# A gated graph network kernel: h0 released early, the residual added in token layout, and the state swapped in two halves

### What does this kernel compute?

```python
for _ in range(3):
    a = einsum('nm,bmd->bnd', adj, h)
    av = concatenate([a, a], axis=-1)
    z = sigmoid(lin(av, w3) + lin(h, u3))
    r = sigmoid(lin(av, w4) + lin(h, u3))
    hv = tanh(lin(av, w5) + lin(r * h, u5))
    h = (1 - z) * h + z * hv
out = layernorm(x + h, axis=-1)     # h starts as x
```

### Which lines change?

- `h0` is read by the first step only; it is loaded again for the next iteration in slots 2 and 3, and split for the matmuls in the same place of a slot as every other state.
- The residual is loaded once more in token layout (`x_res`) and added to the state that came back, ahead of the statistics, in slots 1 and 2 of the next iteration. Statistics and normalisation work on `y` in place.
- `turned`, `tok`, `ytok` and the DRAM buffer have the feature half `c` as an outer dimension instead of the innermost. Each half is sent by a DMA of its own and read back by four, in runs of 128 bytes (before: one send, four reads in runs of 256 bytes), with semaphores for each half, and the aggregation of a half waits for that half.
- The stores of `y` are issued a slot later. After the last step the transposed state is added to `x_res` by VectorE straight from PSUM.

```diff
-        turned = [sb(f"turned{s}", [P, GB, NQ, Q, C]) for s in range(STREAMS)]
-        tok = [sb(f"tok{s}", [P, GB, P, C]) for s in range(STREAMS)]
-        ytok = [sb(f"ytok{s}", [P, GB, P, C]) for s in range(STREAMS)]
-        back = [nc.dram_tensor(f"back{s}", (GB, NQ, Q, NQ, Q * C), F32, kind="Internal").ap()
+        turned = [sb(f"turned{s}", [P, C, GB, NQ, Q]) for s in range(STREAMS)]
+        tok = [sb(f"tok{s}", [P, C, GB, P]) for s in range(STREAMS)]
+        ytok = [sb(f"ytok{s}", [P, C, GB, P]) for s in range(STREAMS)]
+        back = [nc.dram_tensor(f"back{s}", (C, GB, NQ, Q, NQ, Q), F32, kind="Internal").ap()
                 for s in range(STREAMS)]
+        x_res = [sb(f"x_res{s}", [P, GB, D]) for s in range(STREAMS)]
         h0 = [sb(f"h0_{s}", [P, C, TOK]) for s in range(STREAMS)]
...
+            def load_x_res(i, s, first):
+                if not first:
+                    sp.wait_ge(y_summed, by_group(i - 1, s))
+                sp.dma_start(x_res[s][:, :, :], x_tok[i * STREAMS + s].rearrange("p (b d) -> p b d", b=GB)
+                             ).then_inc(x_res_in[s], 16)
...
             def swap(q):
                 qi, qk = q
                 s, t = where(qk)
-                sp.wait_ge(turn_done, by_slot(qi, qk, C - 1))
-                sp.dma_start(back[s].rearrange("b i f j e -> (i f) b (j e)"),
-                             turned[s].rearrange("p b j e c -> p b (j e c)")
-                             ).then_inc(sent[s], 16)
-                sp.wait_ge(sent[s], sent_by(qi, t))
                 to, landed = (tok[s], tok_in[s]) if t < T - 1 else (ytok[s], ytok_in[s])
-                for j in range(NQ):
-                    sp.dma_start(to[j * Q:(j + 1) * Q, :, :, :].rearrange("f b (i e) c -> f (b i) (e c)", i=NQ),
-                                 back[s][:, :, :, j, :].rearrange("b i f e -> f (b i) e")
-                                 ).then_inc(landed, 16)
+                for c in range(C):
+                    sp.wait_ge(turn_done, by_slot(qi, qk, c))
+                    sp.dma_start(back[s][c].rearrange("b i f j e -> (i f) b (j e)"),
+                                 turned[s][:, c, :, :, :].rearrange("p b j e -> p b (j e)")
+                                 ).then_inc(sent[s][c], 16)
+                for c in range(C):
+                    sp.wait_ge(sent[s][c], sent_by(qi, t))
+                    for j in range(NQ):
+                        sp.dma_start(to[j * Q:(j + 1) * Q, c, :, :].rearrange("f b (i e) -> f (b i) e", i=NQ),
+                                     back[s][c, :, :, :, j, :].rearrange("b i f e -> f (b i) e")
+                                     ).then_inc(landed[c], 16)
 
             def slot(i, k, first, last):
                 q = before(i, k)
                 if q:
                     swap(q)
-                if k == 0 and not first:
-                    sp.wait_ge(h_done, by_slot(i - 1, SLOTS - 1, C - 1))
-                    load_h0(i, 1)
                 if k < STREAMS and not last:
                     sp.wait_ge(a_done, by_slot(i, k, C - 1))
                     load_x(i + 1, k)
-                if k == 3 and not first:
-                    store_y(i - 1, 0)
-                if k == 4 and not first:
-                    store_y(i - 1, 1)
-                if k == SLOTS - 1 and not last:
-                    sp.wait_ge(h_done, by_slot(i, SLOTS - 2, C - 1))
-                    load_h0(i + 1, 0)
+                if k in (2, 3) and not last:
+                    sp.wait_ge(h_done, by_slot(i, k - 2, C - 1))
+                    load_h0(i + 1, k - 2)
+                if k in (3, 4):
+                    load_x_res(i, k - 3, first)
+                if k in (4, 5) and not first:
+                    store_y(i - 1, k - 4)
...
-                if t == 0:
-                    pe.wait_ge(h0_lo_done, by_group(i, s, C))
-                else:
-                    pe.wait_ge(feat_lo_done, by_fed(i, k - STREAMS, 1))
+                pe.wait_ge(feat_lo_done, by_fed(i, k, C - 1))
...
-            def split_h0(i, s):
-                act.wait_ge(h0_loaded[s], i * 16 + 16)
-                for c in range(C):
-                    nc.scalar.activation(feat[s][:, 0, c, :], h0[s][:, c, :], ACT.Copy).then_inc(h0_hi_done, 1)
+            def feed(i, k, c):
+
+                s, t = where(k)
+                if t == 0:
+                    act.wait_ge(h0_loaded[s], i * 16 + 16)
+                else:
+                    act.wait_ge(h_done, by_slot(i, k - STREAMS, c))
+                nc.scalar.activation(feat[s][:, 0, c, :], h_of(k)[:, c, :], ACT.Copy).then_inc(feat_hi_done, 1)
 
             def slot(i, k, first, last):
                 q = before(i, k)
                 for o in range(C):
                     act.wait_ge(u_done, by_slot(i, k, o))
                     nc.scalar.activation(u[:, o, :], ps_r[:, o, :], ACT.Copy).then_inc(u_copied, 1)
-                    if q and where(q[1])[1] < T - 1:
-                        qs, _ = where(q[1])
-                        act.wait_ge(h_done, by_slot(*q, o))
-                        nc.scalar.activation(feat[qs][:, 0, o, :], h[qs][:, o, :], ACT.Copy
-                                             ).then_inc(feat_hi_done, 1)
+                    if not (last and k == SLOTS - 1):
+                        feed(*after(i, k), o)
                 if q:
...
-                if k == SLOTS - 1 and not last:
-                    split_h0(i + 1, 0)
-                if k == 0:
-                    split_h0(i, 1)
                 tanh(i, k)
...
                 qi, qk = q
-                s, t = where(qk)
+                s, _ = where(qk)
                 dve.wait_ge(step_done, by_slot(qi, qk, c))
-                ins = nc.vector.tensor_tensor(h[s][:, c, :], cand[:, c, :], h_of(qk)[:, c, :], ALU.add)
-                ins.then_inc(last_h if t == T - 1 else h_done, 1)
-
-            def add_x(q, c):
-                qi, qk = q
-                s, _ = where(qk)
-                dve.wait_ge(last_h, by_group(qi, s, C) - (C - 1 - c))
-                nc.vector.tensor_tensor(h[s][:, c, :], h[s][:, c, :], h0[s][:, c, :], ALU.add
+                nc.vector.tensor_tensor(h[s][:, c, :], cand[:, c, :], h_of(qk)[:, c, :], ALU.add
                                         ).then_inc(h_done, 1)
 
             def turn(q, c):
                 qi, qk = q
                 s, t = where(qk)
 
-                if c == 0 and t > 0:
-                    dve.wait_ge(tok_in[s], tok_in_by(qi, t - 1))
-                elif c == 0 and not (isinstance(qi, int) and qi == 0):
-                    dve.wait_ge(ytok_in[s], ytok_in_by(qi - 1))
+                if t > 0:
+                    dve.wait_ge(tok_in[s][c], tok_in_by(qi, t - 1))
+                elif not (isinstance(qi, int) and qi == 0):
+                    dve.wait_ge(ytok_in[s][c], ytok_in_by(qi - 1))
                 dve.wait_ge(h_done, by_slot(qi, qk, c))
-                nc.vector.transpose(turned[s][:, :, :, :, c].rearrange("p b j e -> p (b j) e"),
+                nc.vector.transpose(turned[s][:, c, :, :, :].rearrange("p b j e -> p (b j) e"),
                                     h[s][:, c, :].rearrange("p (n f) -> p n f", f=Q)
                                     ).then_inc(turn_done, 1)
 
+            def add_x(i, s):
+                for c in range(C):
+                    dve.wait_ge(ytok_in[s][c], ytok_in_by(i))
+                dve.wait_ge(x_res_in[s], i * 16 + 16)
+                nc.vector.tensor_tensor(y[s].rearrange("p b (c d) -> p b c d", c=C),
+                                        ytok[s].rearrange("p c b d -> p b c d"),
+                                        x_res[s].rearrange("p b (c d) -> p b c d", c=C), ALU.add
+                                        ).then_inc(y_summed, 1)
+
             def norm_stats(i, s):
-                dve.wait_ge(ytok_in[s], ytok_in_by(i))
+                dve.wait_ge(y_summed, by_group(i, s))
                 for b in range(GB):
-                    ins = nc.vector.bn_stats(stats[s][:, b, :],
-                                             ytok[s][:, b, :, :].rearrange("p d c -> p (d c)"))
+                    ins = nc.vector.bn_stats(stats[s][:, b, :], y[s][:, b, :])
                 ins.then_inc(stats_done, 1)
...
                 scale_by_z(q, 1)
-                if last_step:
-                    add_x(q, 0)
                 split_a(i, k, 1)
                 new_h(q, 1)
                 turn(q, 0)
-                if last_step:
-                    add_x(q, 1)
                 turn(q, 1)
 
-            def slot(i, k, first, last):
+            def slot(i, k, first, last, second=False):
                 q = before(i, k)
                 if q:
                     begin(i, k, first)
-                if q and where(q[1])[1] < T - 1:
-                    qs, _ = where(q[1])
+                if not (last and k == SLOTS - 1):
                     for c in range(C):
-                        dve.wait_ge(feat_hi_done, by_fed(*q, c))
```

(84 more changed lines are left out.)

### What did one profiled run look like?

How to read it: one execution, slowest core, us unless ns; L and a number is a source line. 1 busy time by engine, 2 the same in 40 slices (tenths; PEclk the granted TensorE clock), 3 DMA queues, 4 the chain that set the end, 5 groups by cost and what they waited for, 6 DMA issues and landing times.

```text
span 1642.7 us, 21213 instructions
## 1 busy us (share of the span) xinstructions
PE 1556.4 (95%) x7304; PEld 1270.3 (77%) x7304; DVE 1207.1 (73%) x2190; ACT 831.7 (51%) x1348; POOL 60.0 (4%) x73
## 2 busy tenths in 40 slices
PE   8999999999899999989999999999999989999996
PEld 6877878788787787878778787787877878778774
DVE  6767778687776867767777677776777867677676
ACT  4545445454554554545555454554545545455453
POOL 0001000000000000000000000000000000000000
PEclk9999999999999999999999999999999999999998
DMA  4232333323333333333233332423333242333322
GB/s 155 65 89 78 113 92 87 105 77 102 89 102 89 85 94 99 92 89 95 83 107 84 94 97 77 115 77 104 88 89 102 89 107 77 97 89 97 82 78 77
DMA packets 265651, 152.40 MB, mean 93 GB/s; under 512 B 203936, under 2 KB 252704, under 8 KB 265632
## 3 DMA queue, kind: packets, MB, share of 16 engines
q1 hardware_dynamic: 264912, 150.57, 32.9%
q10 hardware_dynamic: 720, 1.58, 0.3%
HBM read 85.53 MB, written 66.58 MB: 93 GB/s over the span
## 4 chain that ended last, share of the span: by engine, by line
PE 57%; DVE 15%; DMA 14%; issue 7%; SPq 3%; ACT 2%; DVEq 0%; POOL 0%; POOLq 0%
PE ps_c L250 21%; PE ps_r L250 20%; PE ps_z L250 11%; DMA h<-x_feat 8%; PE ps_a L267 6%; DMA back<-turned 6%; SPq L204 3%; DVE cand L447 3%; DVE turned L473 3%; DVE cand L441 2%; DVE a L411 2%; DVE h L454 2%; DVE h L461 1%; ACT feat L349 1%; DVE feat L411 1%
## 5 line engine op out<-in xcount | busy, mean ns | idle before, releaser
L250 PE MATMUL ps_r<-a,w_parts 128*128 128x512 f32 x1152 | 302.1, 413 | 49.0 <-DVE a L411 49.0
L250 PEld LDWEIGHTS ps_r<-a,w_parts 128*128 128x128 f32 x1152 | 221.0, 195 | 118.9 <-issue 39.2
L250 PE MATMUL ps_r<-feat,u_parts 128*128 128x512 f32 x1152 | 293.6, 404 | 14.6 <-DVE feat L411 14.2
L250 PE MATMUL ps_z<-a,w_parts 128*128 128x512 f32 x1152 | 285.5, 396 | 0.0
L250 PE MATMUL ps_c<-a,w_parts 128*128 128x512 f32 x1152 | 284.4, 395 | 0.0
L250 PE MATMUL ps_c<-rh,u_parts 128*128 128x512 f32 x1152 | 284.1, 395 | 0.0
L441 DVE TENSOR_TENSOR cand<-cand,h 128x512 f32<-128x512 f32 x190 | 130.8, 688 | 175.1 <-ACT cand L338 175.1
L250 PEld LDWEIGHTS ps_z<-a,w_parts 128*128 128x128 f32 x1152 | 217.6, 189 | 53.7
L250 PEld LDWEIGHTS ps_r<-feat,u_parts 128*128 128x128 f32 x1152 | 210.1, 189 | 62.4 <-issue 11.6
L250 PEld LDWEIGHTS ps_c<-a,w_parts 128*128 128x128 f32 x1152 | 215.9, 187 | 52.9
L250 PEld LDWEIGHTS ps_c<-rh,u_parts 128*128 128x128 f32 x1152 | 215.9, 187 | 52.9
(11 more groups left out here) (41 smaller groups left out, 1115.8 us busy)
## 6 DMA issues: line engine op xcount, KB each, us to landing
back<-turned SPq DMA_DIRECT2D x95, 512.0 KB, 2.9
tok<-back SPq DMA_DIRECT2D x256, 128.0 KB, 3.2
x_in<-x_tok SPq DMA_DIRECT2D x32, 512.0 KB, 4.7
out<-y SPq DMA_DIRECT2D x32, 512.0 KB, 2.6
h<-x_feat SPq DMA_DIRECT2D x31, 512.0 KB, 4.5
ytok<-back SPq DMA_DIRECT2D x124, 128.0 KB, 3.2
raw_w<-w_t SPq DMA_DIRECT2D x2, 512.0 KB, 7.7
raw_u<-u_t ACTq DMA_DIRECT2D x2, 256.0 KB, 7.3
```

Of the source, the lines that this page charges most:

```text
L250: last = pe.matmul(ps[:, o, :], wt[name][:, w, c, o * P:(o + 1) * P], parts[:, d, c, :], start=begin and c == 0 and n == 0, stop=end and c ...
```

### What were the times without the change?

| | before |
|---|---|
| time, median of 3 | 1642.87 us (1640.35 to 1644.2) |
| the profiled execution's own time, and its span | 1644.51 us, 1642.7 us |
| mean granted TensorE clock | 0.986 |
| TensorE busy | 1556.4 us, 95% |
| VectorE busy | 1207.1 us, 73% |
| ScalarE busy | 831.7 us, 51% |
| DMA packets of the main queue | 264,912 (203,936 of all under 512 bytes), 32.9% of 16 engines |
| chain of waits: TensorE, VectorE, DMA | 57%, 15%, 14% |
| of it DMA h<-x_feat, DMA back<-turned | 8%, 6% |
| TensorE idle ahead of ps_r, for VectorE's `a` and `feat` | 49.0 us, 14.2 us |

### What was expected?

TensorE was taken to bound four of six slots, with a stall from the late h0 load at each iteration's turn. 1642.9 - 85 - 1 gives 1557, plus 2 us for late arrivals: 1559 us, range 1548 to 1584.

### Faster or slower?

New time over old: 0.9412, so faster.

| | before | after |
|---|---|---|
| time, median of 4 | 1643.02 us (1640.35 to 1644.2) | 1546.18 us (1545.02 to 1547.09) |
| span of the profiled execution | 1642.7 us | 1544.5 us |
| mean granted TensorE clock | 0.986 | 0.995 |
| time of one iteration (mean of the second to the fifteenth) | 101.26 us | 94.72 us |

The ratio is 0.9412, with a 95% interval of 0.9396 to 0.9429: 96.8 us less. The forecast was 1559 us with a range of 1548 to 1584, so the kernel is faster than the range allowed, by 2 us.

A forecast was written before the change was run, and what follows sets the result against it.

The forecast's parts named there:

- The stall sits at the turn of the iteration: Turn between iterations: TensorE bounds four of six slots, something else bounds the turn; 100.9 us an iteration against 95.2 for six slots.
- h0's hold until the residual is added is what makes the load late: At the turn: single h0 is held until the residual is added, and its load (4.48 us) starts only then.
- ScalarE's split ahead of the tanh: At the turn: behind the h0 load follow ScalarE's split, ahead of the tanh in its order, VectorE's backlog and the gates.
- The turn's size: 5.7 us, 15 times, 85 us: At the turns: all six slots become like the mid ones, so 15 turns x 5.7 us = 85 us less.
- The small terms: 1 us less in the tail, 2 us more for late arrivals: Tail loses one addition and trades two copies, about 1 us less; 2 us added for small late arrivals.
- The second half of the state lands 0.4 to 1.9 us ahead of the aggregation: Swap: second half estimated landing at 764 to 765.5, wanted only at 766.9, half an aggregation later; fits narrowly.
- the further 1 us that the prediction guessed for the smaller packets: Swap's reads: packets of half the size cost perhaps 1 us, besides 1.9 us for four more issues.
- VectorE has room for the addition in slots 1 and 2: Slots 1 and 2: the added 1,024-element addition takes about 1.4 us and fits VectorE's 2.66 us idle before the tanh.
- The way to the slower side, packets of 128 bytes too slow: Swap: second half over 1.4 us late in each of 64 slots takes back 85 us, about 1655 us; slower: 0.04.

### Why the prediction missed its range, and why the kernel is faster

The main cause of the measured gain is that the load of h0 is no longer issued behind the swap in SyncE's queue. Issuing the two loads of an iteration ahead of the swap, and nothing else of the change, took the kernel from 1640.6 to 1557.4 us (ratio 0.9494, 0.9478 to 0.9509), 83 of the 97 us. Loading h0 three slots early and moving the additions and the split out of the turn, with the old swap, gave 1551.3 us, 6.1 us less again. Sending and reading contiguous halves gave the last 5 to 7 us, to 1546.2 us. The kernel came out 1.8 us below the forecast range of 1548 to 1584 us, mainly because one term of the sum was too small.

- **The stall sits at the turn of the iteration.** Right, but it takes three slots of six and not two, as the prediction had it: three slots were TensorE without a gap (15.87 us each), and the loss was in the last slot ahead of the turn and the two behind it (17.03, 19.34 and 17.58 us in the second iteration). After, every slot is 15.785 us.
- **h0's hold until the residual is added is what makes the load late.** Half right. The prediction had the load start as soon as the residual is added; it started 5.7 us later. With h0 still held but its load issued 0.2 us after it is free, the kernel took 1557.4 us; with a buffer of its own for the residual, so that h0 was loaded three slots earlier, it took 1556.1. The hold was affordable. What was not was the queue: SyncE waits there for the swap's send to land (2.9 us) and issues four reads (1.91 us) before it comes to a load whose buffer is free.
- **ScalarE's split ahead of the tanh.** Right, and 31 us of it. With the split moved behind the tanh and the load as late as ever, the kernel took 1610.4 us, against 1641.6.
- **The turn's size: 5.7 us, 15 times, 85 us.** This is the step that failed, a term of the sum sized too small. The measured saving is 6.54 us an iteration (101.26 less 94.72), 98 us in 15. The 0.85 us that were missing have two parts. 0.35 us: the prediction read one iteration, 100.9 us long, and the mean of fourteen is 101.26. About 0.5 us: it took the mid slot of 15.87 us for the floor, but the floor fell too, to 15.785 in all six slots, because the aggregation's stationary operand is now contiguous (in the slots that read the loaded input it always was). The diff shows that, and the prediction gave it no term. 0.85 x 15 is 13 us.
- **The small terms: 1 us less in the tail, 2 us more for late arrivals.** Both missed. The late arrivals did not come. The tail grew: from the first gate matmul of the last slot to the end of the span it took 32.1 us before (1642.7 less 1610.64) and 33.2 after (1544.5 less 1511.33), as the eight reads and the addition to the state that came back stand on the chain there with nothing to hide them. With the measured terms the sum is 1642.9 less 98.1 plus 1.1, 1545.9 us.
- **The second half of the state lands 0.4 to 1.9 us ahead of the aggregation.** Right in kind, too pessimistic. After, the queue's issues in slot 3 (start, length):

```profile
724.83 0.96 SPq L205 DMA_DIRECT2D back<-turned  x2
727.20 4.04 SPq L211 DMA_DIRECT2D tok<-back  x8
...
731.34 0.43 SPq L185 DMA_DIRECT2D h<-x_feat  x1
```

and the microseconds in which the reads end (length of the stretch; busy us and instructions of TensorE, its weight loads, VectorE, ScalarE and GpSimd; granted clock, DMA share, GB/s):

```profile
731.00:732.00 1.00, 1.00 (x6) 0.80 (x5) 1.00 (x4) 0.56 (x1) 0.00 (x0) 1.00 0.73 117
732.00:733.00 1.00, 1.00 (x6) 0.82 (x5) 0.12 (x1) 0.00 (x0) 0.00 (x0) 1.00 0.92 116
733.00:734.00 1.00, 1.00 (x6) 0.82 (x5) 0.00 (x0) 0.00 (x0) 0.00 (x0) 1.00 0.73 272
```

The reads run at 117 GB/s until about 733, when the faster h0 load takes over, and the aggregation begins at 735.37: some 2.4 us ahead, where before the last bytes came 3.3 us ahead. The reads start 6.07 us into the slot (727.20 less 721.13) instead of 7.15 (758.84 less 751.69), since a half is sent first, and take 5.8 us from the first issue to the last byte instead of 3.8. Those 2 us are the four extra issues (4.04 less 1.91); the further 1 us that the prediction guessed for the smaller packets, from no row, does not show.

- **VectorE has room for the addition in slots 1 and 2.** Right. It takes 1.22 us, not 1.4, and what is left of the gap before the tanh is 1.40 us, of 2.66 before (start, length, instruction, idle before; slot 2 of the kernel after; slot 1 has the same lengths and gap):

```profile
714.96 1.22 DVE L466 TENSOR_TENSOR y<-ytok,x_res 128x1024 f32<-128x1024 f32 x1
...
716.21 1.41 DVE L474 BATCH_NORM_STATS2 stats<-y 128x6 f32<-128x256 f32 x4
...
719.02 0.69 DVE L433 TENSOR_TENSOR cand<-cand,h 128x512 f32<-128x512 f32 x1 [1.40 <-ACT cand L339]
```

- **The way to the slower side, packets of 128 bytes too slow.** They are slower, but stay hidden: the new swap added to the kernel without it gains 5 to 7 us and shows no wait for it. The time given for this case, 1655 us, did not fit its own working either: 85 us taken back from the gain is no gain, 1643 us.

### What carries over to other kernels?

When a load's buffer comes free in time and the data still comes late, look at what its issuing queue waits for ahead of it: reordering two issues in this kernel was worth 83 us, as much as a buffer of its own. An engine that waits in order for late data passes the delay on to whatever stands behind it, here the tanh, and that alone was 31 us. And a floor taken from undisturbed stretches holds only if the change leaves their instructions as they are; read the period over many iterations, not one.

### What did the runs show of the hardware?

**A strided stationary operand costs TensorE time.** The same eight fp32 matmuls of 128x128 (recorded as sixteen), in the kernel before, from a contiguous operand and from one with a step of two elements (8 bytes):

```profile
731.65 1.95 PE L267 MATMUL ps_a<-adj,x_in 128*128 128x128 f32 x16
...
765.77 2.04 PE L267 MATMUL ps_a<-adj,tok 128*128 128x128 f32 x16
```

0.09 us in each eight, and in the kernel after both take the shorter time. It lies in the weight loads: in the kernel before, the median load takes 197 ns from the stepped operand and 192 from the contiguous one. The Trainium skill, SBUF — State Buffer, Door 1: The DMA port swizzle, says that accesses to one 16-byte line run at full bandwidth with two or more hits a line, and that fp32 may step up to four elements for free. A step of two has two hits a line, and here it was not free: by that rule this layout change would be worth nothing, and it measured 0.09 us for each aggregation. The measurement decides.

**Runs of half the size came at little more than half the rate.** One row each for a send in runs of 1 KB and the reads in runs of 256 bytes, before, and for a send in runs of 512 bytes, after (columns as above):

```profile
757.00:758.00 1.00, 1.00 (x6) 0.82 (x5) 0.64 (x2) 0.43 (x1) 0.00 (x0) 1.00 1.01 350
...
760.00:761.00 1.00, 1.00 (x6) 0.82 (x5) 1.00 (x3) 0.69 (x1) 0.00 (x0) 1.00 0.96 218
```

```profile
758.00:759.00 1.00, 1.00 (x6) 0.82 (x5) 0.66 (x2) 0.41 (x1) 0.00 (x0) 1.00 0.92 283
```

The swap's reads ran at 218 GB/s in runs of 256 bytes and at 117 to 124 GB/s in runs of 128, at a DMA share of 0.96 and about 0.75. The share below 1 says that the engines weren't full: the reads in runs of 128 were also held by their issue, eight in 4.04 us, and 512 KB in 4.04 us are 130 GB/s, so how much the packet itself costs isn't separated here. The sends ran at 350 GB/s in runs of 1 KB, at a share of 1.01, and at 283 GB/s in runs of 512 bytes, at a share of 0.92 (286 at 0.97 from 726 to 727 us). The Trainium skill, DMA: Bandwidth & Descriptors, Specifications, puts the smallest transfer for full rate at 512 bytes. The reads, both below that size and both below 350 GB/s, fit it; the send in runs of 512 bytes does not.

**The clock dropped in some turns, and it cost little.** In the kernel before, two turns one after the other, with waits of 1.95 and 1.96 us, and the microseconds of the second:

```profile
720.35 3.07 PE L250 MATMUL ps_r<-a,w_parts 128*128 128x512 f32 x12 [1.95 <-DVE a L411]
...
821.47 4.61 PE L250 MATMUL ps_r<-a,w_parts 128*128 128x512 f32 x12 [1.96 <-DVE a L411]
```

```profile
821.00:822.00 1.00, 0.53 (x2) 0.43 (x3) 1.00 (x3) 0.00 (x0) 0.00 (x0) 0.86 0.00 0
822.00:823.00 1.00, 1.00 (x4) 0.81 (x3) 1.00 (x2) 0.00 (x0) 0.00 (x0) 0.50 0.00 0
823.00:824.00 1.00, 1.00 (x4) 0.71 (x4) 0.85 (x2) 0.00 (x0) 0.00 (x0) 0.50 0.00 0
...
825.00:826.00 1.00, 1.00 (x6) 0.82 (x5) 0.69 (x1) 0.00 (x0) 0.00 (x0) 0.93 1.02 350
```

After the wait the granted clock is at its lower level, 1.2 of 2.4 GHz, until about 825, and the twelve matmuls that follow take 4.61 us instead of the 3.07 of the turn before, which had no drop. Its earlier wait, for `feat`, was 0.75 us where this one's was 0.95, and no run separates what decides. Nine of the fifteen turns had a drop, and there the twelve matmuls took 4.2 to 4.6 us.

The lower clock did not make these turns longer by that much. Slots 0 and 1 together took 36.9 us on average in the nine turns with a drop and 36.7 in the six without: TensorE was off the chain of waits there, which ran through the load and VectorE, and a slower TensorE found the next slot's data waiting. After the drop above the next slot had one wait, of 1.03 us; after the turn without a drop it had two, of 0.53 and 1.41 us. So the mean clocks (0.986 before, 0.995 after) must not be turned into time: 1.4% and 0.5% of the spans would be 15 us of the gain, and these turns show some 0.2 us in each of nine. In the kernel with the split behind the tanh no wait of TensorE in mid-run was longer than 1.63 us, no turn had a drop, and the mean clock was 0.996.
